# Tail of a fused attention and expert kernel: output product in 16-bit halves, experts shared by three engines, store in two parts

### What does this kernel compute?

```python
# x: 1024 tokens of width 128; ctx: 6404 tokens of width 128
x = x + attention0(layernorm(x), ctx, mask, ...)   # 16 heads of width 8
x = x + experts0(layernorm(x), ...)                # 16 experts, 4 chosen per token
x = x + attention1(layernorm(x), ctx, ...)         # 16 heads of width 64
x = x + experts1(layernorm(x), ...)                # 8 experts, 2 chosen per token

# the end of attention1: heads beside each other give 1024 columns
out = out.transpose(0, 2, 1, 3).reshape(b, n, 1024)
return out @ Wo + bo                               # Wo is 1024 x 128

# experts1
logits = x @ Wg                                    # 8 logits per token
gate = softmax(logits)
top_val, top_idx = top_k(gate, 2)
top_w = top_val / (sum(top_val) + 1e-9)
x_experts = einsum('btd,edm->btem', x, We)         # every expert is a 128 x 128 product
out = sum of the chosen experts' rows, each times its top_w
```

### What does the change do?

- `Wo` is scaled by 256 and split into a high and a low 16-bit half by GpSimd, after the experts of the earlier stage. The attention outputs are no longer divided by 16 (the factor stays in them); ScalarE copies each transposed chunk out as its 16-bit high half, and VectorE takes the difference as the low half. The product is three 16-bit products (high by high, high by low, low by high) in place of one of 32 bits.
- The product of a chunk for all 8 tiles stands between the transpositions: chunk c is multiplied, then chunk c + 2 is transposed.
- The bias `bo` is added to the residual inside attention 1, after step 53, by VectorE; in the tail VectorE scales the product and adds it in one instruction.
- Of the 8 experts, VectorE scales and adds four. ScalarE scales the other four into a buffer of two tiles in SBUF, GpSimd sums them in two additions, and VectorE adds the sum to the residual.
- The store goes in two halves of four tiles, each when its tiles are done.

```diff
@@ -231,11 +231,11 @@
         w1f_at = r.at
         w1f = r.take(3 * H * D1)
         r = Region(arena, w1f_at)
-        wos = r.take(8 * D).rearrange("p (c n) -> p c n", c=8)
+        wos = r.take(8 * D)
         we1s = r.take(E1 * D)
-        bo1 = r.take(D)
-        wg1s = r.take(E1)
         probs_c = r.take(2 * SQ)
+        wo_hi = r.take(8 * D, F16).rearrange("p (c n) -> p c n", c=8)
+        wo_lo = r.take(8 * D, F16).rearrange("p (c n) -> p c n", c=8)
         assert r.at <= w1f_at + 2 * H * P + H * D1
         r = Region(arena, w1f_at + 2 * H * P + H * D1)
         lat_at = r.at
@@ -253,10 +253,14 @@
         probs_b = r.take(2 * SQ)
         plow_b = r.take(2 * SQ, F16)
         o1 = r.take(QT * H * D1).rearrange("p (t n) -> p t n", t=QT)
+        bo1 = r.take(D)
+        wg1s = r.take(E1)
         assert r.at <= W1_AT, r.at
         probs1 = [probs[:, :, :].rearrange("p b n -> p (b n)"), probs_b, probs_c, probs_d]
         plow1 = [xhat[:, :, :].rearrange("p t d -> p (t d)").bitcast(F16), plow_b]
-        oT = arena[:, 0:8 * SQ].rearrange("p (c n) -> p c n", c=8)
+        oT_hi, oT_lo = (arena[:, i * 4 * SQ:(i + 1) * 4 * SQ].bitcast(F16).rearrange("p (c n) -> p c n", c=8)
+                        for i in range(2))
+        ex_part = o1[:, 0:1, 0:2 * 4 * D].rearrange("p t (b i d) -> p (t b) i d", b=2, i=4)
 
         def pair_weights(w, which, p):
 
@@ -325,6 +329,10 @@
         ld_ew = [sem(f"ld_ew{b}") for b in range(EWBUF)]
         ld_w1 = sem("ld_w1")
         ld_end = sem("ld_end")
+        wo_split = sem("wo_split")
+        gates1_ready = sem("gates1_ready")
+        part_ready = sem("part_ready")
+        part_summed = sem("part_summed")
         stored = sem("stored")
 
         raw_zeroed = sem("raw_zeroed")
...
@@ -526,11 +534,13 @@
                 sp.wait_ge(y_ready, e - EWBUF + 1)
                 sp.dma_start(ewb[:, e % EWBUF, :], ew0[e, :, :]).then_inc(ld_ew[e % EWBUF], 16)
             sp.wait_ge(w1_split, 1)
-            for dst, src in ((wos, wo), (we1s, we1), (bo1, bo), (wg1s, wg1)):
+            for dst, src in ((wos.rearrange("p (c n) -> p c n", c=8), wo), (we1s, we1), (bo1, bo), (wg1s, wg1)):
                 sp.dma_start(dst, src).then_inc(ld_end, 16)
-            sp.wait_ge(out_ready, 1)
-            sp.dma_start(out.rearrange("(t p) d -> p t d", p=P), xres[:, :, :]).then_inc(stored, 16)
-            sp.wait_ge(stored, 16)
+            tiles = out.rearrange("(t p) d -> p t d", p=P)
+            for t in (0, QT // 2):
+                sp.wait_ge(ex1_added, t + QT // 2)
+                sp.dma_start(tiles[:, t:t + QT // 2, :], xres[:, t:t + QT // 2, :]).then_inc(stored, 16)
+            sp.wait_ge(stored, 32)
 
         @block.gpsimd
         def _(pool):
@@ -557,6 +567,18 @@
                 pool.wait_ge(ld_ew[e % EWBUF], 16 * (e // EWBUF + 1))
                 nc.gpsimd.tensor_scalar(nbias[:, e % EWBUF, :], ewb[:, e % EWBUF, 3 * P:3 * P + 2], -1.0, LIMIT,
                                         ALU.mult, ALU.add).then_inc(nb_ready, 1)
+
+            pool.wait_ge(ld_end, 64)
+            step(nc.gpsimd.tensor_scalar(wos, wos, SW, None, ALU.mult))
+            hi, lo = (w.rearrange("p c n -> p (c n)") for w in (wo_hi, wo_lo))
+            step(nc.gpsimd.tensor_copy(hi, wos))
+            nc.gpsimd.tensor_tensor(lo, wos, hi, ALU.subtract).then_inc(wo_split, 1)
+
+            for t in range(QT):
+                pool.wait_ge(part_ready, t + 1)
+                z = ex_part[:, t % 2, :, :]
+                step(nc.gpsimd.tensor_tensor(z[:, 0:2, :], z[:, 0:2, :], z[:, 2:4, :], ALU.add))
+                nc.gpsimd.tensor_tensor(z[:, 0, :], z[:, 0, :], z[:, 1, :], ALU.add).then_inc(part_summed, 1)
 
         def act_sqrt(act, n, std, var):
             act.wait_ge(var_ready, n)
@@ -807,12 +829,21 @@
 
             for c in range(8):
                 act.wait_ge(oT_ready, c + 1)
-                nc.scalar.copy(oT[:, c, :], S[:, c % 2, :]).then_inc(oT_copied, 1)
+                nc.scalar.copy(oT_hi[:, c, :], S[:, c % 2, :]).then_inc(oT_copied, 1)
             act_sqrt(act, 7, xstd, xvar)
             act.wait_ge(hatT_ready, 4)
             nc.scalar.copy(xT1, S[:, 0, :]).then_inc(hatT_copied, 1)
             act.wait_ge(gmax_done, 2)
             nc.scalar.activation(gate1[:, :, :], lg1[:, :, :], ACT.Exp).then_inc(gexp_done, 1)
+            act.wait_ge(gates1_ready, 1)
+            for t in range(QT):
+                act.wait_ge(ex1_ready, t + 1)
+                if t >= 2:
+                    act.wait_ge(ex1_added, t - 1)
+                for i in range(4):
+                    last = nc.scalar.mul(ex_part[:, t % 2, i, :], M4[t % 4][:, 1, i * P:(i + 1) * P],
+                                         gate1[:, t, 4 + i:5 + i])
+                last.then_inc(part_ready, 1)
 
         @block.tensor
         def _(pe):
@@ -1200,19 +1231,33 @@
                     scores1(g + 2)
                 pv1(g)
 
-            pe.wait_ge(acc_read, 3 * PAIRS)
-            for c in range(8):
+            def out_transposes(c):
+
                 if c >= 2:
                     pe.wait_ge(oT_copied, c - 1)
+                    pe.wait_ge(oT_low, c - 1)
                 for t in range(QT):
                     last = nc.tensor.transpose(S[:, c % 2, t * P:(t + 1) * P], o1[:, t, c * P:(c + 1) * P], ident)
                 last.then_inc(oT_ready, 1)
-            pe.wait_ge(ld_end, 64)
-            pe.wait_ge(oT_copied, 8)
-            for t in range(QT):
-                for c in range(8):
-                    last = nc.tensor.matmul(T4[:, t // 4, (t % 4) * P:(t % 4 + 1) * P], oT[:, c, t * P:(t + 1) * P],
-                                            wos[:, c, :], start=(c == 0), stop=(c == 7))
+
+            pe.wait_ge(acc_read, 3 * PAIRS)
+            out_transposes(0)
+            out_transposes(1)
+            pe.wait_ge(wo_split, 1)
+            for c in range(8):
+                pe.wait_ge(oT_copied, c + 1)
+                pe.wait_ge(oT_low, c + 1)
+                for t in range(QT):
+                    o = T4[:, t // 4, (t % 4) * P:(t % 4 + 1) * P]
+                    tile = slice(t * P, (t + 1) * P)
+                    nc.tensor.matmul(o, oT_hi[:, c, tile], wo_hi[:, c, :], start=(c == 0 and t % 4 == 0), stop=False,
+                                     skip_group_check=True)
+                    nc.tensor.matmul(o, oT_hi[:, c, tile], wo_lo[:, c, :], start=False, stop=False,
+                                     skip_group_check=True)
+                    last = nc.tensor.matmul(o, oT_lo[:, c, tile], wo_hi[:, c, :], start=False, stop=(c == 7),
+                                            skip_group_check=True)
+                if c + 2 < 8:
+                    out_transposes(c + 2)
             last.then_inc(proj_ready, 1)
 
             transposes(4, xhat, S[:, 0, :])
@@ -1702,10 +1747,10 @@
 
                 dve.wait_ge(pair_pv, (p + 1) * KT)
                 banks = T4[:, 0:2, 0:6 * AW].rearrange("p k (b w) -> p k b w", w=AW)
-                nc.vector.tensor_scalar(rec1[:, 0:12].rearrange("p (k b) -> p k b", k=2), banks[:, :, :, D1], SA, None,
+                nc.vector.tensor_scalar(rec1[:, 0:12].rearrange("p (k b) -> p k b", k=2), banks[:, :, :, D1], 1.0, None,
                                         ALU.mult).then_inc(out_step, 1)
                 nc.vector.tensor_scalar(rec1[:, 12:16], T4[:, 2, 0:4 * AW].rearrange("p (b w) -> p b w", w=AW)[:, :, D1],
-                                        SA, None, ALU.mult).then_inc(out_step, 1)
+                                        1.0, None, ALU.mult).then_inc(out_step, 1)
                 dve.wait_ge(out_step, 3 * p + 2)
                 nc.vector.reciprocal(rec1, rec1).then_inc(out_step, 1)
                 dve.wait_ge(out_step, 3 * p + 3)
@@ -1721,15 +1766,20 @@
                 low1(g)
                 if g and g % KT == 0:
                     output1(g // KT - 1)
+                if g == KT + 1:
+                    dve.wait_ge(ld_end, 64)
+                    step(nc.vector.tensor_tensor(xres[:, :, :], xres[:, :, :],
+                                                 bo1.unsqueeze(1).to_broadcast([P, QT, D]), ALU.add))
                 for n in slots_at.get(g - 1, ()):
                     low_half(n)
             output1(PAIRS - 1)
 
+            for c in range(8):
+                dve.wait_ge(oT_copied, c + 1)
+                nc.vector.tensor_tensor(oT_lo[:, c, :], S[:, c % 2, :], oT_hi[:, c, :], ALU.subtract).then_inc(oT_low, 1)
             dve.wait_ge(proj_ready, 1)
-            dve.wait_ge(ld_end, 64)
-            step(nc.vector.tensor_tensor(xres[:, :, :], xres[:, :, :], y8, ALU.add))
-            step(nc.vector.tensor_tensor(xres[:, :, :], xres[:, :, :], bo1.unsqueeze(1).to_broadcast([P, QT, D]),
-                                         ALU.add))
+            step(nc.vector.scalar_tensor_tensor(out=xres[:, :, :], in0=y8, scalar=1.0 / (SA * SW), in1=xres[:, :, :],
+                                                op0=ALU.mult, op1=ALU.add))
```

(26 more changed lines are left out.)

### Where does the old version spend its time?

One profiled execution on the slowest core, in us unless ns is written; L12 is line 12 of the kernel. 1 busy time (PEld: TensorE's weight loads), 2 busy tenths in 40 slices (PEclk: granted clock), 3 DMA queues, 4 the chain that ended last, 5 costly groups with the idle time before them and its releaser, 6 DMA issues.

```text
span 2088.5 us, 62943 instructions
## 1 busy us (share of the span) xinstructions
PE 1859.6 (89%) x28767; PEld 1097.7 (53%) x28767; DVE 1813.1 (87%) x1870; ACT 1627.0 (78%) x1679; POOL 33.5 (2%) x49
## 2 busy tenths in 40 slices
PE   2878888857959999999999999999999999999985
PEld 0322222224545666666666666666666666666663
DVE  7888888636779999989999999998999999999966
ACT  1756666645649999989899998898999989899960
POOL 1120000000000000000000000000000000000000
PEclk7689999978979999999999999999999999999997
DMA  4000000020100000000000000000000000000000
GB/s 158 1 1 1 1 1 1 1 49 15 52 1 2 3 3 3 3 2 2 3 3 3 3 3 2 3 3 2 3 3 2 3 2 3 3 3 3 3 2 11
DMA packets 12554, 18.80 MB, mean 9 GB/s; under 512 B 5362, under 2 KB 10004, under 8 KB 12156
## 3 DMA queue, kind: packets, MB, share of 16 engines
q1 hardware_dynamic: 11736, 13.89, 2.2%
q10 hardware_dynamic: 548, 0.83, 0.1%
HBM read 14.19 MB, written 0.52 MB: 7 GB/s over the span
## 4 chain that ended last, share of the span: by engine, by line
PE 62%; DVE 23%; ACT 10%; issue 4%; DMA 1%; ACTq 0%; POOL 0%; DVEq 0%; POOLq 0%
PE S L1163 20%; PE A L1180 8%; PE A L1184 7%; PE A L1182 7%; PE A L907 4%; DVE probs L1384 4%; PE A L943 4%; DVE xhat L1699 4%; DVE arena L1696 4%; ACT arena L792 3%; ACT arena L797 3%; DVE arena L1679 2%; DVE arena L1691 2%; PE S L1093 1%; PE A L1137 1%
## 5 line engine op out<-in xcount | busy, mean ns | idle before, releaser
L1163 PE MATMUL S<-arena 64*128 64x512 f16 x4896 | 600.9, 378 | 2.4 <-DVE arena L1679 1.4
L1696 DVE SCALAR_TENSOR_TENSOR arena<-arena 128x2048 f16<-128x2048 f32 x204 | 467.6, 2292 | 78.8 <-ACT arena L797 78.5
L1180 PEld LDWEIGHTS A<-arena 128*128 128x128 bf16 x4896 | 443.0, 98 | 140.2 <-issue 89.2
L1180 PE MATMUL A<-arena 128*128 128x65 f16 x4896 | 479.5, 193 | 9.7 <-DVE xhat L1699 6.4
L1182 PE MATMUL A<-arena 128*128 128x64 f16 x4896 | 476.6, 192 | 0.0
L792 ACT ACTIVATE arena<-S 128x1024 f32<-128x1024 f32 x408 | 396.4, 1025 | 92.0 <-PE S L1163 91.9
L1182 PEld LDWEIGHTS A<-arena 128*128 128x128 bf16 x4896 | 447.7, 98 | 0.0
L797 ACT ACTIVATE arena<-arena 128x2048 f32<-128x2048 f32 x204 | 390.1, 1912 | 6.5
L1163 PEld LDWEIGHTS S<-arena 64*128 64x128 f16 x4896 | 200.1, 94 | 268.7 <-issue 43.7
L1184 PE MATMUL A<-arena 128*128 128x65 f16 x3264 | 317.1, 194 | 0.0
L1184 PE MATMUL A<-arena,xhat 128*128 128x65 f16 x3264 | 317.0, 194 | 0.0
(11 more groups left out here) (236 smaller groups left out, 2436.3 us busy)
## 6 DMA issues: line engine op xcount, KB each, us to landing
arena<-in_ctx_t SPq DMA_DIRECT2D x1, 3328.0 KB, 13.5
arena<-in_ew SPq DMA_DIRECT2D x16, 193.0 KB, 2.4
arena<-in_w SPq DMA_DIRECT2D x1, 1024.0 KB, 8.1
probs<-in_w ACTq DMA_DIRECT2D x1, 576.0 KB, 5.0
xres<-in_x SPq DMA_DIRECT2D x1, 512.0 KB, 5.8
arena<-in_w SPq DMA_DIRECT2D x1, 512.0 KB, 8.4
arena<-in_wo SPq DMA_DIRECT2D x1, 512.0 KB, 3.8
arena<-in_we SPq DMA_DIRECT2D x1, 512.0 KB, 4.6
```

The source lines that it names most:

```text
L1163: last = nc.tensor.matmul(S4[:, 2 * half + a, :], k[rows, keys], q[rows, p % 2, n], start=(i == 0), stop=(i == 2))
L1180: nc.tensor.matmul(o, p_hi, v1[:, t, a, D1:VW], start=(t == 0 and q % 3 == 0 and a == 0), stop=False, skip_group_check=True)
L1696: nc.vector.scalar_tensor_tensor(out=plow1[g % 2], in0=w, scalar=EXP_LO, in1=hi, op0=ALU.max, op1=ALU.subtract).then_inc(low_done, 1)
```

### How long did it take before?

| what | us |
|---|---|
| time, median of 3 executions (lowest to highest) | 2089.94 (2088.45 to 2094.43) |
| time of the profiled execution | 2090.28 |
| its span | 2088.5 |
| first transposition of the tail starts at | 2019.06 |
| one copy of a transposed chunk by ScalarE (128 x 1024), mean | 1.013 |
| last product with `Wo` ends, VectorE goes on at | 2044.63 |
| gates of the last experts ready, first scaled expert at | 2068.04 |
| the store is issued at | 2084.83 |
| granted TensorE clock, mean from 2019.60 to 2024.40 | 0.64 |
| granted clock, mean from 2024.40 to 2030.00, and from 2030.00 to 2044.60 | 1.00 |
| granted clock, mean from 2053.00 to 2059.60 | 0.50 |

### What did the forecast say?

Behind attention 1 one engine at a time was taken to set the end, so cuts to that chain come off the time: 8.9 us gained less 1.5 given back, 7.4 us faster, 2082.5 us, range 2079.5 to 2087.0.

### What happened to the run time?

The kernel needs nearly the same time, 0.4% less.

The changed kernel takes 2081.35 us, median of 6 executions (2080.48 to 2083.51); the kernel before took 2089.45 us beside it (2088.45 to 2094.43). The ratio is 0.996, with a 95% interval of 0.9948 to 0.9973. The profiled execution took 2083.19 us, with a span of 2081.4.

What follows compares the result with a forecast made beforehand.

Steps and rivals of the forecast that it cites:

- product, first transposition to its sum: Tail behind attention 1: 16-bit products between transpositions, about 2.45 us a chunk, TensorE and the way round binding equally; 2.8 us gained.
- bias addition out of the tail: Tail, behind the product with `Wo`: the bias addition leaves it, 1.2 us gained.
- last experts: End of the tail: VectorE 2.1 us for four experts of two tiles, TensorE binding the second half; 4.1 us gained.
- store in halves: End of the kernel: half a store saves perhaps 0.8 of 3.7 us.
- bias addition inside attention 1: Attention 1, whose engines are nearly full: the bias addition there gives back up to 1.2 us.
- GpSimd's split of `Wo`: GpSimd's split beside busy engines: gives back about 0.3 us.
- The way to a slower kernel: Product in the tail: short waits hold the clock at half, product 10.7 us longer, about 2096 us; slower given 0.06.

### Why was the prediction right, and which of its terms were not?

The kernel became 8.1 us faster (2089.45 to 2081.35, ratio 0.996, interval 0.9948 to 0.9973) because the serial chain behind attention 1 got shorter: from the first transposition of the tail to the end of the span it went from 69.4 to 62.0 us in the two profiles. 7.4 us were forecast, 2082.5 us in a range of 2079.5 to 2087.0. The main part is the product with its bias: alone it gave 4.75 us (2089.63 to 2084.88). The last experts on three engines alone gave 2.7 us (2089.63 to 2086.91). These two make 7.5 of the 8.1. The store in halves was not timed alone; the profiles give it about 1 us. So the parts add as far as the times can tell: the interval of the ratio is a gain of 5.6 to 10.9 us.

| term | predicted, us | measured, us |
|---|---|---|
| product, first transposition to its sum | -2.8 | -3.8 in the two profiles (25.57 to 21.80); -2.9 with the first transpositions at 1.2 GHz in both (25.57 to 22.69) |
| bias addition out of the tail | -1.2 | -1.2 |
| last experts | -4.1 | -2.4 at full clock (16.63 to 14.21); -1.5 in the profile (15.15) |
| store in halves | -0.8 | -1.0 (3.8 to 2.78) |
| bias addition inside attention 1 | up to +1.2 | +0.9 |
| GpSimd's split of `Wo` | +0.3 | not seen (the first division in attention 1, behind the split, starts at 808.17 us, 808.78 before) |

Read with the clock alike on both sides (first transpositions at 1.2 GHz, last experts at 2.4), the measured terms come to 6.6 us, 0.8 less than the forecast sum and 1.5 less than the times moved. The last experts gave 1.7 us less than forecast; the two costs were 0.6 smaller, and product and store gave 0.3 more. That the sum came so near is in part luck. Where the other 1.5 us come from no run shows; they lie inside the interval. Some of it may be the clock: in the profiles, four of the six kernels with the 16-bit product had the first transpositions at full clock, and neither of the two with the 32-bit product.

- **Product: right, mechanism and size.** The forecast took TensorE's work on a chunk and the way round through ScalarE's copy and VectorE's difference to be as long, about 2.45 us; a chunk measured 2.42 (two in 4.83 us, TensorE waiting 0.23 of it). It is the order that brings most of it. With 16-bit products but all transpositions ahead of them, the stretch took 24.88 us, against 22.69 in the new order and 25.57 before, all three with the first transpositions at the low clock: 0.7 us come from the halves and 2.2 from putting the products into the waits of the transpositions. This holds for that sequence of steps: 32-bit products in the new order were not tried. In the old order the halves save 3.8 us of TensorE (14.53 to 10.7 us), and most of it goes into the new wait for VectorE's difference, as the transpositions take about 14 us in place of 11.
- The products start 0.056 us apart with a weight load before each. The Trainium skill (TensorE: Matmul & The Clock Gate, "Back-to-back issue gap") gives about 81 ns for such a pair at 128 columns; this trace does not agree (with the transpositions ahead, 192 pairs ran in 10.7 us at a granted clock of 1.00), and the measurement decides.
- **Last experts: the step that failed.** The prediction took GpSimd's 1 us a tile as hidden and TensorE's refill (1.85 us a tile) as the bound, and so arrived at 4.1 us; it was 2.4 at full clock. With TensorE's refill cut to 8 of 512 columns a pair of tiles still took 3.40 us, exactly as with whole refills at full clock, so the refill was not the bound. The bound is a loop through the buffer, which holds two tiles. ScalarE scales two tiles (1.09 us each); GpSimd adds twice for each (0.72 and 0.45); VectorE, which has waited 0.49 us, adds the second tile's sum (0.29), scales its own experts of the next pair (2.15) and adds that pair's first sum (0.63 where it meets an addition of GpSimd); only then may ScalarE overwrite that half of the buffer. In the timeline with the experts alone changed such a round runs from the end of one pair's first addition (2069.97) to that of the next pair but one (2076.77): 6.80 us, twice 3.40. VectorE's order of instructions is a part of it, but the buffer closes it: with room for all 8 tiles the second pair fell to 2.66 us and the stage from 14.2 to 13.6, where VectorE waits for TensorE before the last pair; with the refill cut as well the middle pairs took 2.63 and 2.47 us and the stage 12.5.
- The sizes in that loop were low, too. GpSimd's row of 128 x 512 in the profile before (1156 ns) is 2.26 ns a column, which the forecast read as 2.1 and without a fixed cost. Its two additions (0.72 us for 256 columns, 0.45 for 128) come to 2.1 ns a column and about 0.18 us each beyond the columns, 1.25 us a tile with the gap between them. VectorE's addition is 0.63 to 0.73 us where it starts 0.14 to 0.24 us behind a larger one of GpSimd; alone it is 0.29.
- **What the forecast did not have: the clock's share.** In the profiled execution of the changed kernel TensorE, after 2.3 us idle, refilled two tiles in 5.28 us at a granted clock of 0.70, and VectorE waited 1.20 us; the stage took 15.15 us and not 14.2. On the other side the same profile had the first transpositions at full clock, 0.9 us better than a variant with the same code up to there that had them at 1.2 GHz. In this one profile the two happen to cancel.
- **The bias addition in attention 1: right.** It cost 0.9 of its 1.22 us there (TensorE's idle time for VectorE 9.7 to 10.6 us; 1210.3 to 1211.2 us from the first division to the tail). Taking it out of the tail gave 1.2 us, so moving it gained only about 0.3 us net.
- **The way to a slower kernel did not occur.** The forecast feared that short waits of TensorE would hold the clock at half through the whole product, by its estimate 10.7 us more; the granted clock was 1.00 from 2023.00 to the product's end.

### What carries over to other kernels?

Behind a long stage, where one engine at a time works, the shortenings added up here (4.75 and 2.7 us alone, 8.1 together with the store), and the best one filled a wait that another hand-over leaves: products between transpositions were worth 2.2 us and the cheaper number format, in the old order, 0.7. Where work goes to a helper engine and back, sum the whole loop through its buffer (scale, add, add back, release, and what the releasing engine does in between), not the busy time of each engine; with a buffer of two tiles that loop was 3.40 us a pair, where 2.47 to 2.63 were reached with buffer and refill out of the way. Work moved out of the tail into a nearly full loop cost most of itself there (0.9 of 1.22 us).

### What did the runs show of the hardware?

- **VectorE and GpSimd hold each other up in additions of two SBUF operands.** VectorE's addition of 128 x 128 takes 0.29 us by itself. In the profile of the changed kernel the one that starts at 2065.99, while GpSimd adds from 2065.84 to 2066.56, takes 0.72 us and ends 0.15 us behind GpSimd's. The other way too: GpSimd's addition takes 0.65 us in place of 0.45 where VectorE's starts beside it, as in the timeline of the kernel with room for all 8 tiles of scaled experts:

```profile
2071.80 0.65 POOL L581 TENSOR_TENSOR arena<-arena 128x128 f32<-128x128 f32 x1
...
2071.86 0.28 DVE L1816 TENSOR_TENSOR xres<-xres,arena 128x128 f32<-128x128 f32 x1
```

  VectorE's scaling, with one operand in PSUM, keeps its pace beside GpSimd's additions (eight in 2.15 us from 2067.41, 0.27 each, with GpSimd adding from 2068.02). The Trainium skill (GPSIMD Engine Reference, "Specifications") says that the SBUF interfaces are shared with VectorE, with contention for instructions with two SBUF inputs; the trace agrees, with 0.72 against 0.29 us.
- **The same instructions at either clock.** After the same 2.0 us of idle time the first 16 transpositions of the tail took 1.97 us in the profiled executions of the changed kernel and of three variants, and 3.57 to 3.59 us in two other variants that have the same code up to there. The order does not decide it: kernels with the new order show both. The refill of two tiles shows the same: 5.28 us after 2.32 us of idle time in the changed kernel (granted clock 0.70), but 3.70 us after 3.02 with the experts alone changed (1.00), so the longer wait had the higher clock. What decides it stays open. In the transpositions it is worth 0.9 us in the new order, more than several of the terms above, so terms read from two profiles need the granted clock beside them.
